# Three inverse roots of an attention block moved from ScalarE to GpSimd

**Profiler page.** One profiled execution on the slowest core, in us unless ns is written; L12 is line 12 of the kernel. 1 busy time (PEld: TensorE's weight loads), 2 busy tenths in 40 slices (PEclk: granted clock), 3 DMA queues, 4 the chain that ended last, 5 costly groups with the idle time before them and its releaser, 6 DMA issues.

```text
span 1049.5 us, 22951 instructions
## 1 busy us (share of the span) xinstructions
PE 959.3 (91%) x6862; PEld 896.7 (85%) x6862; DVE 790.0 (75%) x2308; ACT 751.8 (72%) x2122; POOL 466.5 (44%) x550
## 2 busy tenths in 40 slices
PE   5679999999899999999999999999997599999991
PEld 3469899998789999988999999999986499999991
DVE  6679998889899877777776777777774766666646
ACT  3268787888788888788878888877885356556541
POOL 4247567868566533433443332222222862222243
PEclk8889999999999999999999999999998699999996
DMA  8789788797456875465557555545302385555313
GB/s 181 182 203 277 211 215 261 223 232 181 121 144 153 227 192 157 120 167 133 135 138 168 134 146 134 124 121 152 82 2 82 126 268 165 172 164 163 104 59 118
DMA packets 146059, 166.18 MB, mean 158 GB/s; under 512 B 79194, under 2 KB 100714, under 8 KB 140816
## 3 DMA queue, kind: packets, MB, share of 16 engines
q1 hardware_dynamic: 129440, 143.58, 52.6%
q0 software_dynamic: 3712, 11.16, 3.4%
q10 hardware_dynamic: 12784, 9.97, 3.0%
HBM read 105.88 MB, written 58.79 MB: 157 GB/s over the span
## 4 chain that ended last, share of the span: by engine, by line
PE 57%; DVE 17%; issue 9%; ACT 9%; DMA 3%; POOL 3%; SPq 1%; ACTq 0%; DVEq 0%; POOLq 0%
PE psO L1094 15%; PE psS L1061 10%; PE psX L1071 9%; PE psP L993 6%; PE psY L1110 6%; ACT wgt_hi L1327 3%; DVE pbuf L1745 2%; DVE gated L2085 2%; DVE pTl L1767 2%; PE psO L1077 2%; PE psP L1006 2%; POOL xg L900 2%; DVE den L1759 1%; PE psP L1023 1%; ACT relu_s L1634 1%
## 5 line engine op out<-in xcount | busy, mean ns | idle before, releaser
L1362 ACT ACTIVATE pbuf<-pbuf,nmax 128x256 f32<-128x256 f32 (+3 forms) x512 | 264.0, 517 | 46.3 <-DVE nmax L1745 45.1
L1061 PE MATMUL psS<-kT,qE 128*128 128x256 f32 (+3 forms) x1024 | 238.1, 317 | 20.3 <-DVE nmax L1745 18.4
L1745 DVE CUSTOM_DVE_ANT_0 pbuf<-psS,mcau 128x256 f32<-128x256 f32 (+3 forms) x512 | 219.7, 435 | 47.5 <-PE psS L1061 41.8
L1767 DVE TENSOR_TENSOR pTl<-psX,pTh 128x512 fp32r<-128x512 f32 x272 | 187.0, 687 | 72.3 <-ACT pTh L1327 71.8
L1327 ACT ACTIVATE pTh<-psX 128x512 fp32r<-128x512 f32 x272 | 160.2, 589 | 54.5 <-PE psO L1094 39.6
L1094 PE MATMUL psO<-pTh,vpad 128*128 128x256 f32 x1088 | 186.9, 294 | 3.1 <-DVE oS L1773 2.3
L1061 PEld LDWEIGHTS psS<-kT,qE 128*128 128x128 f32 x1024 | 160.1, 192 | 34.5 <-DVE nmax L1745 28.1
L806 POOL TENSOR_TENSOR ol<-oS,oh 128x256 fp32r<-128x256 f32 x128 | 94.7, 740 | 200.3 <-ACT oh L1327 195.8
L1071 PE MATMUL psX<-idn,pbuf 128*128 128x128 f32 x1088 | 162.6, 275 | 2.8 <-DVE pTl L1767 2.7
L1094 PEld LDWEIGHTS psO<-pTh,vpad 128*128 128x128 f32 x1088 | 150.1, 190 | 10.3 <-DVE oS L1773 5.3
L1071 PEld LDWEIGHTS psX<-idn,pbuf 128*128 128x128 f32 x1088 | 126.4, 141 | 9.4 <-DVE pTl L1767 3.3
(11 more groups left out here) (297 smaller groups left out, 2360.5 us busy)
## 6 DMA issues: line engine op xcount, KB each, us to landing
qE<-qd SPq DMA_DIRECT2D x128, 256.0 KB, 6.0
qd<-st SPq DMA_DIRECT2D x24, 1024.0 KB, 4.7
mrawV<-in_w_moe SPq DMA_DIRECT2D x32, 384.0 KB, 3.6
mrawB<-in_w_moe SPq DMA_DIRECT2D x32, 384.0 KB, 3.4
kT<-kd SPq DMA_DIRECT2D x64, 128.0 KB, 4.7
kT<-kd SPq DMA_DIRECT2D x32, 256.0 KB, 4.3
qd<-tmp SPq DMA_DIRECT2D x8, 1024.0 KB, 4.2
kd<-st SPq DMA_DIRECT2D x5, 1024.0 KB, 4.8
```

The source lines that it names most:

```text
L1061: last = mm(psS[j % 2][:, 0:n], qE[:, g % 2, j, t * P:(t + 1) * P], kT[:, g % 2, c, k0:k0 + n], start=(c == 0), stop=(c == 1))
L1362: nc.scalar.activation(pj, pj, ACT.Exp, bias=nmax[:, u % 4, j:j + 1], scale=-1.0, accum_out=sums[:, u % 4, j:j + 1]).then_inc(a_exp, 1)
L1745: V.tensor_tensor_reduce(probs(u, j), psS[j % 2][:, 0:n], mcau[:, SEQ - n:], -SCALE, 3e38, ALU.add, ALU.min, nmax[:, u % 4, j:j + 1]).then ...
L1767: V.tensor_tensor(pTl[:, kt % 2, :], psX[kt % 2][:, :], pTh[:, kt % 2, :], ALU.subtract).then_inc(v_pl, 1)
```

**Timings so far.**

| what | before |
|---|---|
| time, median of 3 (range) | 1053.52 us (1050.95 to 1053.64) |
| the profiled execution: its time, its span | 1051.03 us, 1049.5 us |
| PE (TensorE), PEld (its weight loads) busy | 959.3 us, 896.7 us |
| DVE (VectorE) busy | 790.0 us |
| ACT (ScalarE) busy | 751.8 us |
| POOL (GpSimd) busy | 466.5 us |
| table loads on the line of Sqrt, L1333 | 5 of 1283 ns |
| table loads on the line of Exp in a unit, L1362 | 6 of 1283 ns |
| all engines, 270 to 290 us | PE 16.36, DVE 17.24, ACT 15.69, POOL 11.65 us |
| all engines, 446 to 466 us | PE 18.91, DVE 14.65, ACT 17.51, POOL 6.73 us |
| all engines, 656 to 676 us | PE 19.58, DVE 13.13, ACT 17.72, POOL 4.65 us |

**Reference program.**

```python
h = _layernorm(x) * (1 + ca) + sa
x = x + ga * _L0_attn_ref(h, ...)          # 32 heads, sliding window of 128, sinks
h = _layernorm(x) * (1 + cb) + sb          # (x - m) / sqrt(v + eps)
# _L0_ffn_ref(h):
g = h + attention(rmsnorm(h, ln1_w), ...)  # 32 heads, causal over 512 here
x = x + gb * (g + moe(rmsnorm(g, ln2_w)))  # t * rsqrt(mean(t*t) + eps) * w
```

**Modification.** The inverse roots n = 2, 4 and 6 are made by GpSimd: a first guess from the bits of the number and three Newton steps, on 128x4 numbers. The first piece (two operations for the start, four for one step) stands behind a `spread`, the second (eight operations for two steps) behind the next unit's `out_low` for n = 2 and 4, and behind the next unit's `spread` for n = 6. Each operation but the last waits for the one before it (`link`). ScalarE's Sqrt and VectorE's reciprocal for these three fall away. n = 3 and 5 stay, and the order of the rest does too.

```diff
@@ -237,6 +237,7 @@
         def stage(pair):
             return sides[SIDE[pair]]
 
+        half, near = cE[:, 0:TB], cR[:, 0:TB]
         biasraw = oS[0:33, :, :].rearrange("p c n -> p (c n)")
         wmod_s = pbuf[:, 0:KC * NMOD].rearrange("p (k n) -> p k n", k=KC)
         tmp0 = pbuf[:, KC * NMOD:KC * NMOD + 4 * SEQ].rearrange("p (c n) -> p c n", c=4)
@@ -389,6 +390,7 @@
         a_sq = sem("a_sq")
         a_ec = sem("a_ec")
         a_root = sem("a_root")
+        g_root = sem("g_root")
         a_rt = sem("a_rt")
         a_bias = sem("a_bias")
         a_trig = sem("a_trig")
@@ -819,6 +821,25 @@
                 link(G.tensor_tensor(yN[:, t, :], yN[:, t, :], GA[:, t // TB, :], ALU.mult))
                 G.tensor_tensor(xN[:, t, :], xN[:, t, :], yN[:, t, :], ALU.add).then_inc(g_x, 1)
 
+            def inverse_root(n, b, half_of):
+
+                at = slice(b * TB, (b + 1) * TB)
+                if half_of == 0:
+                    pool.wait_ge(v_var, n + 1)
+                    apart(pool)
+                    link(G.tensor_scalar(half[:, :], vare[:, at], -0.5, None, ALU.mult))
+                    link(G.tensor_scalar(rs[:, at].bitcast(I32), vare[:, at].bitcast(I32), -0.5, float(0x5F3759DF),
+                                         ALU.mult, ALU.add))
+                for i in ((0, ), (1, 2))[half_of]:
+                    link(G.tensor_tensor(near[:, :], rs[:, at], rs[:, at], ALU.mult))
+                    link(G.tensor_tensor(near[:, :], near[:, :], half[:, :], ALU.mult))
+                    link(G.tensor_scalar(near[:, :], near[:, :], 1.5, None, ALU.add))
+                    last = G.tensor_tensor(rs[:, at], rs[:, at], near[:, :], ALU.mult)
+                    if i < 2:
+                        link(last)
+                if half_of:
+                    last.then_inc(g_root, 1)
+
             def tables(piece):
                 if piece == 0:
                     pool.wait_ge(v_pj, ITEM["q", NG // 2 - 1, 1])
@@ -839,6 +860,8 @@
                 seg, r = divmod(u, SEGU)
                 if 0 <= u - 4 < NU:
                     out_low(u - 4)
+                if seg in (1, 2) and r == 8:
+                    inverse_root(2 * seg, seg - 1, 1)
                 if seg == 2 and 8 <= r < 20:
                     tables(r - 8)
                 if seg in (1, 2) and 3 <= r < 3 + TB:
@@ -851,6 +874,10 @@
                     rope_sum(ahead(u)[:2])
                 if 0 <= u - 1 < NU:
                     spread(u - 1)
+                if seg in (1, 2) and r == 7:
+                    inverse_root(2 * seg, seg - 1, 0)
+                if seg == 3 and r in (9, 10):
+                    inverse_root(6, 0, r - 9)
                 if u == SEGU - 1:
                     rows = yg.rearrange("(t p) d -> p t d", p=P)
                     first, end = (MAXT + 2) * 7 // 8, MAXT + 2
@@ -1412,11 +1439,10 @@
                     if r // 2 < 15:
                         clear(r // 2)
                 if seg in (1, 2):
-                    if r == 8:
-                        root(2 * seg, b)
                     if 9 <= r < 9 + TB:
                         n = TB * (seg - 1) + r - 9
                         square(n, (v_u, n + 1))
+                if seg in (1, 2):
                     if r == 13:
                         root(2 * seg + 1, b)
                 if seg == 3:
@@ -1424,8 +1450,6 @@
                         for i in range(2):
                             t = 2 * (r - 5) + i
                             square(t, (v_ye, 2 * TB + t + 1))
-                    if r == 9:
-                        root(6, b)
                 if seg == 4 and r in (2, 4):
                     for i in range(2):
                         square(TB + r - 2 + i, (v_ye, 3 * TB + r - 1 + i))
@@ -1680,7 +1704,10 @@
                 return V.scalar_tensor_tensor(dst, dst, rs[:, t:t + 1], s[:, b, :], ALU.mult, ALU.add)
 
             def finish_root(n, at):
-                dve.wait_ge(a_root, n + 1)
+                if n in (2, 4, 6):
+                    dve.wait_ge(g_root, n // 2)
+                    return
+                dve.wait_ge(a_root, {0: 1, 1: 2, 3: 3, 5: 4, 7: 5}[n])
                 link(V.reciprocal(rs[:, at], sd[:, at]))
 
             def mean_square(n, at):
```

**Effect.** Run time stayed within half a per cent, down by 0.33%.

The changed kernel took 1048.90 us, median of 7 runs (1046.94 to 1050.03), against 1051.99 us of the kernel before (7 runs, 1050.95 to 1053.64). The ratio is 0.9967, with a 95% interval of 0.9955 to 0.9978: faster by about a third of a per cent.

What follows compares the result with a forecast made beforehand. VectorE paces around the first root, TensorE in attention's later half. At most 2.3 + 0.9 + 0.4 = 3.6 us could be won; after GpSimd's cost 0.6, 0.6 and 0.4 us, 1.6 us in all: 1051.9 us, range 1048.6 to 1055.0.

Steps and rivals of the forecast that it cites:

- a change of less than 0.3% as the likeliest case: Whole kernel: within 0.3% had chance 0.53, faster by over 0.3% 0.30, slower by over 0.3% 0.17.
- That the table loads and the reciprocal sit on the path: Each moved root: takes two table loads (the second 1.28 us) and the root from ScalarE, a reciprocal from VectorE.
- That VectorE sets the pace at the first root, and that its waits bound the gain at 2.3 us,: First moved root: VectorE's 1.44 us idle and two shorter waits of 0.4 to 0.5 us bound the gain.
- That GpSimd's late spread of the denominators takes back most of the first root's gain, so that 0.6 us stays,: Windowed segment: GpSimd, busy without a gap, moves the spread from 273.90 to about 279.6; 0.6 of 2.3 us left.
- 0.41 us per linked operation: GpSimd's pieces: a successor starts 0.41 us after its predecessor began, so 5.7 us for a root.
- The second root at 0.9 us and the third at 0.4 us as the most that can be won: Second and third moved roots: TensorE waits 0.93 and about 0.42 us behind the same chain; counted 0.6 and 0.4 us.
- That GpSimd's second piece would make VectorE wait for the root: Causal segments: the pieces fit, but the second may end up to 1 us later than VectorE wants the root.
- The way to the slower side: First root: GpSimd's 5.7 us delays low part and spread, VectorE waits too; 3 us net loss, 1056.7 us; slower chance 0.17.

Runs made afterwards that it cites:

- the repeat: The changed kernel itself, unedited, run once more for a second trace: 1049.33 us against 1053.10 us of the kernel before, ratio 0.9966.

**Why the prediction was right or wrong.**

The forecast was a gain of 1.6 us, from 1053.5 us (the median of three executions of the kernel before) to 1051.9 us, with a change of less than 0.3% as the likeliest case. The kernel became faster by 3.1 us (1048.90 against 1051.99 us, seven executions each, ratio 0.9967, interval 0.9955 to 0.9978), about twice the forecast and beyond the noise.

**The main cause is the Sqrt of three roots with their six table loads of 1.28 us, which left ScalarE's queue in the middle of attention.** With the three Sqrt put back on ScalarE and their results unused, while GpSimd still made the roots that were used, the kernel took 1052.64 us against 1053.10 us (ratio 0.9990, interval 0.9977 to 1.0002): the gain was gone, and TensorE's wait of 0.93 us behind the second root was back. Attention runs as 128 units, a unit being one query tile against one group of four heads. The change moved the units behind each of the three roots forward by 1.97, 1.84 and 0.85 us, 4.66 us in all; with the Sqrt back it was 0.23, 0.18 and 0.20 us.

- *That the table loads and the reciprocal sit on the path* was right. The reciprocal that VectorE saves (0.17 us) fits the 0.2 us per root that stayed with the Sqrt back; the loads are the rest. A load took 1283 ns in every row, and at the first root of the kernel before, the Exp starts 1.30 us after its load starts (274.75 behind 273.45).
- *That VectorE sets the pace at the first root, and that its waits bound the gain at 2.3 us,* was right in the main: 1.97 us came, and 2.02 us in a second trace. But one of the three waits in that sum, 0.41 us, was for TensorE's scores and not for ScalarE, and it stayed (0.80 us in the changed kernel, 0.39 us without GpSimd's work). The two that went are 0.49 + 1.44 = 1.93 us, and the reciprocal's 0.2 us was not in the sum. So the size of the bound was partly luck.
- *That GpSimd's late spread of the denominators takes back most of the first root's gain, so that 0.6 us stays,* was the step that failed most. The spread did become late and TensorE did wait 0.62 us for it, but VectorE, which sets the pace there, did not come to wait. With all of GpSimd's work for the roots left out, and VectorE making a first guess of 0.19 us itself, the spread came 4.40 us earlier and the first root gave 1.92 us instead of 1.97. So GpSimd's work cost about 0.2 us there at most, where the forecast took 1.7 us off. The prediction had said in its first sentence that VectorE paces here, and then charged a wait of TensorE in full. It also took 0.41 us per linked operation from a pair whose second member was a large one; between small ones it measured 0.28 to 0.31 us, and the root took 4.0 us instead of 5.7.
- *The second root at 0.9 us and the third at 0.4 us as the most that can be won* were mis-sized. They gave 1.84 and 0.85 us. From one group of TensorE's transposes to the next across the second root it was 3.49 us and is 1.86 us, 1.63 us won, where the printed waits add up to 1.10 us; unhindered matmuls start 0.24 us before the modelled end of those ahead of them, so each printed wait hides about 0.24 us. The reciprocal's 0.2 us comes on top. That GpSimd's second piece would make VectorE wait for the root (the forecast counted 0.6 of the 0.9 us) did not happen: no wait of VectorE for GpSimd shows at the roots in the two traces of the changed kernel.
- *The way to the slower side*, 3 us lost, did not come. Its 1056.7 us is also mis-added: 3 us on 1053.5 us are 1056.5 us.
- *What the prediction did not have:* 1.5 us were given back at the last unit of attention. In the four traces without loads at the first root, TensorE's granted clock is low there (0.52 of full speed over 3.5 us in the changed kernel) and four matmuls take 1.05 us instead of 0.64; in the three traces with those loads it is not, and the low stretch lies at the first root instead (0.53 over 3.4 us). There it cost nothing that shows: without GpSimd's work the gain of the first root is 1.94 us at the unit that starts at 281.10 us in the kernel before, just as the stretch begins, and 1.92 us at the unit after it. TensorE's pause ahead of the last unit is the same 2.30 to 2.32 us in all seven traces. So the first root alone, moved by itself, won 1.99 us and kept 0.50 us at the last unit. Why the low stretch moves is open. It goes with these loads in all seven traces, but the four without them are also those whose units come 2 us or more earlier, and no run tells the two apart.

By the last unit 2.79 us were left in one trace of the changed kernel and 2.99 us in another, near the 3.1 us between the medians and the 3.8 us of the repeat (1049.33 against 1053.10 us, ratio 0.9966, interval 0.9951 to 0.9980). A single pair of traces need not show that much: from the first trace of the kernel before to that of the changed kernel the span shrank by 1.0 us only (1049.5 to 1048.4 us), as the changed kernel came to the units of the first root 0.5 us later and lost 1.2 us behind attention. Behind attention, all five traces of edited kernels have another low stretch of TensorE's clock of 3.4 us (at 838 us or at 859 to 862 us), the one with the Sqrt put back too, and the two traces of the kernel before have none; from the last unit to the end they took 254.3 to 255.7 us against 252.8 and 253.6 us. So this loss does not follow the loads, and its cause is open. The kernel before spread over 4.9 us in 22 runs.

**What to carry to other kernels.**

Each Sqrt that stood alone between exponentials cost ScalarE two table loads of 1.28 us here, and in this pipeline of engines in order each Sqrt with its loads held up the engine that sets the pace: 0.65 to 1.8 us each time, without the reciprocal's 0.2 us. Look for such a function, used once between many of another, by the table loads on both sides of it. A slow, tiny computation may go to an engine with room even where it makes that engine late; ask whether the engine that sets the pace in that stretch comes to wait, not whether some engine does (at the first root TensorE waited 0.62 us for GpSimd, and VectorE's scaling behind it had no idle time). And read what a wait of TensorE is worth from start to start across it (1.63 us at the second root), not from the idle time printed in front of the matmul (1.10 us).

**What the runs showed of the hardware.**

The loss at the last unit of attention came in four traces of four without the loads at the first root and in none of three with them, though TensorE's wait before it is 2.30 to 2.32 us in all seven. Along with a gain in one stage, a low stretch of the clock (0.53 and 0.52 of full speed over some 3.4 us) thus moved from a place where it cost nothing that shows to one where it cost 1.5 us. TensorE had been busy for 1.00 of 3.40 us before it fell at the first root and for 1.09 of 3.40 us before it fell at the last unit; in the kernel before, the clock stayed at 1.00 at the last unit, with the same 1.09 us ahead of it.

VectorE's operation yN<-yN,rs,modb took 1.39 us beside GpSimd operations of 128x512 (at 276.32 us in the changed kernel) and 0.48 us when GpSimd was idle (at 277.05 us in the run without GpSimd's work). Whether VectorE's operations also take longer beside GpSimd's root on 128x4 numbers was not measured by itself; all of its work for the roots cost about 0.2 us per root at most.

Units 117 and 124 of attention lost about 0.25 and 0.2 us in the kernels that make all three roots on GpSimd, and not in those that make none or only the first there. What causes it is open.
